# Image values stored in DRAM as 1040-byte stretches without zeros, one output store per text pair, and a new order of each engine's work

### What does this kernel compute?

```python
h = concat([tokenise(x), txt], axis=1)          # 32 sequences: 16 image + 128 text tokens, 192 wide
h = h + attn(layernorm(h), W_Q, W_K, W_V, W_O)  # causal, 12 heads of 64
h = h + moe(layernorm(h), Wr, w1, b1, w2, b2)   # 8 experts, top 2, capacity 864

def attn(r, W_Q, W_K, W_V, W_O):
    Q, K, V = (einsum('hmk,bsm->hbsk', W, r) for W in (W_Q, W_K, W_V))
    soft = softmax((einsum('hbqk,hbsk->hbqs', Q, K) + causal_mask) / sqrt(64))
    heads = einsum('hbqs,hbsv->hbqv', soft, V)
    return einsum('nd,bqn->bqd', W_O, concat_heads(heads))
```

### What was edited?

`vimg_d` becomes a row per image token of three stretches, one for each `r`, of 8 x 65 float16 (1040 bytes): heads 2r, 2r+1 of the two halves, high and low parts. It holds no zeros, so the fill of 4680 KB, its source `zv` and the wait for it go. `store_v` writes 260-byte runs instead of 130-byte runs, with the same 12 DMAs. `load_vi` issues three DMAs, each of 16 rows of 1040 bytes placed at two partition ranges, instead of two of 48 rows of 3120 bytes; the zeros of `vi` stand in SBUF from the start. The probabilities of image tokens (`pi`) go to the partitions that fit. V weights are loaded in natural head order, with one DMA a stretch instead of four, and `v16` is read through `head_of`. A text pair's two output tiles are stored by one DMA. The orders of PE, DVE, ACT, POOL and SyncE are new, both for the repeated step, which now begins about half a step earlier in a pair's work, and for the last step. The number of matmuls is the same.

The orders of PE and SyncE are shown; those of the other three are left out.

```diff
@@ -76,7 +76,7 @@
 
 def build(nc, x, txt, gam, bet, wemb, bemb, wq, wk, wv, wo, wr, w1, b1, w2, b2, out):
     himg_d = nc.dram_tensor("himg_d", (NI * IT, D), F32, kind="Internal").ap()
-    vimg_d = nc.dram_tensor("vimg_d", (NI * IT * 3, 2 * H * (DH + 1)), F16, kind="Internal").ap()
+    vimg_d = nc.dram_tensor("vimg_d", (NI * IT, 3, 8 * (DH + 1)), F16, kind="Internal").ap()
     xg_d = nc.dram_tensor("xg_d", (NE * CAP, ROW), I32, kind="Internal").ap()
 
     with ExitStack() as ctx:
@@ -150,11 +150,8 @@
         nxl = sb("nxl", [P, 2, 3, 3 * XP * 16], F16, early)
         tte = sb("tte", [P, 60, P], F16, early)
         him = sb("him", [P, 4, D], F32, early)
-        zv = sb("zv", [P, 2 * H * (DH + 1)], F16, early)
 
         c_set = sem("c_set")
-        c_zv = sem("c_zv")
-        zvd = sem("zvd")
         ld_x = sem("ld_x")
         ld_gm = sem("ld_gm")
         ld_bt = sem("ld_bt")
@@ -193,7 +190,7 @@
 
         SPLITS = [(0, 0), (1, 1), (2, 0), (3, 1)]
 
-        LDW = [16 * 6, 16 * 12, 16 * 6, 16 * (12 + 4)]
+        LDW = [16 * 3, 16 * 6, 16 * 3, 16 * (12 + 4)]
 
         def split_hi(a, n, what, place):
             a.wait_ge(ld_w[n], LDW[n])
@@ -270,14 +267,9 @@
                             sp.wait_ge(sp_hi, 1)
                             sp.wait_ge(sp_lo, 1)
                         for r, p0, k in KB[what]:
-                            for n, w in ((0, wq), (1, wk)):
+                            for n, w in ((0, wq), (1, wk), (2, wv)):
                                 sp.dma_start(stage[p0:p0 + k, place, n * HD:(n + 1) * HD].rearrange("p (h d) -> p h d", h=H),
                                              w[:, r:r + k, :].rearrange("h m d -> m h d")).then_inc(ld_w[lot], 16)
-                            for g in range(4):
-                                h0 = head_of(3 * g)
-                                sp.dma_start(stage[p0:p0 + k, place, 2 * HD + g * D:2 * HD + (g + 1) * D]
-                                             .rearrange("p (r d) -> p r d", r=3),
-                                             wv[h0:h0 + 5:2, r:r + k, :].rearrange("h m d -> m h d")).then_inc(ld_w[lot], 16)
                     else:
                         sp.wait_ge(sp_hi, 2)
                         sp.wait_ge(sp_lo, 2)
@@ -286,13 +278,10 @@
                             sp.dma_start(stage[p0:p0 + 64, 1, pos // 2 * D:(pos // 2 + 1) * D],
                                          wo[h * DH:(h + 1) * DH, :]).then_inc(ld_w[lot], 16)
                         load192(sp, lambda b, p0, k: wr32[p0:p0 + k, b, :], lambda r, k: wr[r:r + k, :], ld_w[lot])
-                sp.wait_ge(c_zv, 1)
-                sp.dma_start(vimg_d.rearrange("(p a) n -> p a n", p=P), zv[:, :].unsqueeze(1).broadcast_to((P, NI * IT * 3 // P, 2 * H * (DH + 1)))).then_inc(zvd, 16)
                 hv = himg_d.rearrange("(p w) n -> p w n", w=4)
                 sp.wait_ge(e_him, 4)
                 sp.dma_start(hv, him[:, :, :]).then_inc(e_st, 16)
                 sp.wait_ge(e_st, 16)
-                sp.wait_ge(zvd, 16)
                 sp.wait_ge(pref, 16 * (2 * NE + 2))
 
             @block.gpsimd
@@ -308,7 +297,6 @@
                 g.memset(zrow[:, :, :], 0).then_inc(c_set, 1)
                 g.memset(halfc[:, :], -0.5).then_inc(c_set, 1)
                 g.memset(identf[:, :], 0.0).then_inc(c_set, 1)
-                g.memset(zv[:, :], 0.0).then_inc(c_zv, 1)
                 g.wait_ge(c_set, 11)
                 for m in (ident, identf):
                     g.affine_select(out=m[:, :], in_=m[:, :], compare_op=ALU.not_equal, fill=1.0, base=0,
@@ -529,12 +517,12 @@
         xt = sb("xt", [P, 2, 3, 2 * P], F16, att)
         kimg = sb("kimg", [P, 2, 6, NI * IT], F16, att)
         v16 = sb("v16", [P, 2, 2, 2, H, DH + 1], F16, att)
-        vi = sb("vi", [P, 2, 2, 4, 3, DH + 1], F16, att)
+        vi = sb("vi", [P, 2, 3, 2, 4, DH + 1], F16, att)
         nm = sb("nm", [P, 2, 3], F32, att)
         p32 = sb("p32", [P, 2, 3, SEQ], F32, att)
         pp = sb("pp", [P, NPB, 7, P], F16, att)
         ph, pl = pp[:, :, 0:3, :], pp[:, :, 3:6, :]
-        pi = pp[:, :, 6, :].rearrange("p n (t m) -> p n t m", t=2)[:, :, :, 0:3 * IT].rearrange("p n t (c r) -> p n t r c", r=3)
+        pi = pp[:, :, 6, 0:6 * IT].rearrange("p n (r t c) -> p n t r c", r=3, t=2)
         pt = sb("pt", [P, NPB, 7, P], F16, att)
         ri = sb("ri", [P, 6], F32, att)
         a32 = sb("a32", [P, 2, 6, DH], F32, att)
@@ -672,6 +660,10 @@
         def live(p):
             return 0 <= p < NPAIR
 
+        def stored(p):
+
+            return 16 * (p + min(p, NPAIR_A))
+
         def turns(p, u):
 
             return 8 // NPB * p + u // NPB + 1
@@ -758,18 +750,18 @@
                 if u % 2 == 0:
                     wait(pe, "pjl", 10 * p + 7 + u // 2)
                 if g == 0 and isb(p):
-                    wait(pe, f"vil{j}", 16 * 2 * (p - 1))
+                    wait(pe, f"vil{j}", 16 * 3 * (p - 1))
                 z = u % 2 * 195
                 if isb(p):
                     for w in range(2):
-                        pe.matmul(ops[:, z:z + 195], pt[:, u % NPB, 6, :],
-                                  vi[:, j, w, g, :, :].rearrange("p r d -> p (r d)"), start=w == 0, stop=False)
+                        pe.matmul(ops[:, z:z + 195].rearrange("p (r d) -> p r d", r=3), pt[:, u % NPB, 6, :],
+                                  vi[:, j, :, w, g, :], start=w == 0, stop=False)
                 for r in range(3):
                     o = ops[:, z + r * 65:z + (r + 1) * 65]
                     st = not isb(p)
-                    pe.matmul(o, pt[:, u % NPB, r, :], v16[:, q, j, 0, 3 * g + r, :], start=st, stop=False)
-                    pe.matmul(o, pt[:, u % NPB, r, :], v16[:, q, j, 1, 3 * g + r, :], start=False, stop=False)
-                    mm = pe.matmul(o, pt[:, u % NPB, 3 + r, :], v16[:, q, j, 0, 3 * g + r, :], start=False,
+                    pe.matmul(o, pt[:, u % NPB, r, :], v16[:, q, j, 0, head_of(3 * g + r), :], start=st, stop=False)
+                    pe.matmul(o, pt[:, u % NPB, r, :], v16[:, q, j, 1, head_of(3 * g + r), :], start=False, stop=False)
+                    mm = pe.matmul(o, pt[:, u % NPB, 3 + r, :], v16[:, q, j, 0, head_of(3 * g + r), :], start=False,
                                    stop=st or r == 2)
                 mm.then_inc(S["pvd"], 1)
 
@@ -840,42 +832,44 @@
             if s == 1:
                 wait(pe, "init", 1)
             if s < TAIL:
+                pv(2, 0)
+                item(1, 4)
+                pv(2, 1)
+                item(1, 5)
+                router(4)
+                scores(1, 0)
+                merge(3, 0)
+                pv(2, 2)
+                item(1, 6)
+                item(1, 7)
+                pv(2, 3)
+                scores(1, 1)
+                item(1, 8)
                 merge(3, 1)
-                transpose_x(0)
                 item(1, 9)
                 pv(2, 4)
+                count(4)
+                transpose_x(0)
+                scores(1, 2)
                 pv(2, 5)
                 item(0, 0)
                 item(0, 1)
-                scores(1, 2)
-                count(4)
-                item(0, 2)
+                scores(1, 3)
                 pv(2, 6)
                 pv(2, 7)
+                item(0, 2)
                 item(0, 3)
-                scores(1, 3)
                 transpose_r(3)
-                item(0, 4)
-                pv(1, 0)
-                item(0, 5)
-                pv(1, 1)
-                scores(0, 0)
-                router(3)
-                item(0, 6)
-                pv(1, 2)
-                merge(2, 0)
-                pv(1, 3)
-                item(0, 7)
-                item(0, 8)
-                scores(0, 1)
             else:
-                merge(3, 1); pv(2, 4); pv(2, 5); transpose_x(0); count(4); scores(1, 2); item(1, 9); pv(2, 6)
-                item(0, 0); pv(2, 7); item(0, 1); scores(1, 3); item(0, 2); pv(1, 0); pv(1, 1); item(0, 3); pv(1, 2)
-                item(0, 4); pv(1, 3); scores(0, 0); item(0, 5); transpose_r(3); pv(1, 4); item(0, 6); pv(1, 5)
-                router(3); scores(0, 1); scores(0, 2); merge(2, 0); merge(2, 1); pv(1, 6); pv(1, 7); count(3)
-                scores(0, 3); item(0, 7); pv(0, 0); pv(0, 1); item(0, 8); item(0, 9); transpose_r(2); pv(0, 2)
-                pv(0, 3); router(2); merge(1, 0); pv(0, 4); pv(0, 5); merge(1, 1); pv(0, 6); pv(0, 7); count(2)
-                transpose_r(1); router(1); merge(0, 0); merge(0, 1); count(1); transpose_r(0); router(0); count(0)
+                pv(2, 0); item(1, 4); pv(2, 1); item(1, 5); router(4); scores(1, 0); pv(2, 2); pv(2, 3); merge(3, 0)
+                merge(3, 1); item(1, 6); pv(2, 4); scores(1, 1); item(1, 7); item(1, 8); pv(2, 5); item(1, 9)
+                count(4); transpose_x(0); scores(1, 2); pv(2, 6); pv(2, 7); item(0, 0); item(0, 1); scores(1, 3)
+                pv(1, 0); item(0, 2); item(0, 3); pv(1, 1); item(0, 4); transpose_r(3); pv(1, 2); scores(0, 0)
```

(227 more changed lines are left out.)

97 lines of the change are left out of this document (13 added, 84 removed).

### What does the profiler show before the change?

One profiled execution on the slowest core, in us unless ns is written; L12 is line 12 of the kernel. 1 busy time (PEld: TensorE's weight loads), 2 busy tenths in 40 slices (PEclk: granted clock), 3 DMA queues, 4 the chain that ended last, 5 costly groups with the idle time before them and its releaser, 6 DMA issues. The chain is left out here.

```text
span 787.8 us, 21880 instructions
## 1 busy us (share of the span) xinstructions
PE 645.3 (82%) x7947; PEld 519.0 (66%) x7947; DVE 566.7 (72%) x1612; ACT 552.8 (70%) x1347; POOL 509.9 (65%) x613
## 2 busy tenths in 40 slices
PE   2599166759999999999899998896309999999994
PEld 2599144548888777787677786775305767777774
DVE  6875125648899999999899998988554655556651
ACT  1876025759989888898788897885137776677760
POOL 8836222437777888888888888887560544444455
PEclk9899659889999999999999999999758999999998
DMA  9954849999999999999899999999306777665433
GB/s 285 235 157 93 306 138 48 156 116 166 176 189 166 198 188 175 184 178 186 189 189 159 193 177 177 174 192 160 73 15 153 157 155 153 133 105 127 65 35 35
DMA packets 296203, 121.23 MB, mean 154 GB/s; under 512 B 250046, under 2 KB 286635, under 8 KB 295840
## 3 DMA queue, kind: packets, MB, share of 16 engines
q1 hardware_dynamic: 284832, 109.10, 73.0%
q0 software_dynamic: 11264, 10.74, 8.5%
HBM read 40.68 MB, written 28.94 MB: 88 GB/s over the span
## 5 line engine op out<-in xcount | busy, mean ns | idle before, releaser
L1537 POOL TENSOR_TENSOR pp<-p,pp 128x384 f16<-128x384 f32 x144 | 132.4, 920 | 51.0 <-ACT pp L1387 49.9
L1886 POOL DMA_INDIRECT out<-y,tok x56 | 89.3, 1594 | 106.0 <-DVE y L1859 104.8
L700 PE MATMUL pj<-xt,wqkvh 128*128 128x256 f16 x648 | 110.7, 282 | 12.0 <-DVE qk L919 10.2
L1867 DVE TENSOR_TENSOR h<-g,h 128x432 f16<-128x432 f32 x96 | 58.3, 608 | 84.7 <-ACT h L1828 84.3
L919 DVE SCALAR_TENSOR_TENSOR qk<-pj,qk 128x512 f16<-128x512 f32 x108 | 73.1, 677 | 27.5 <-ACT qk L1352 27.1
L1387 ACT ACTIVATE pp<-p 128x384 f16<-128x384 f32 x144 | 79.4, 551 | 16.7 <-DMA pt<-pp 16.6
L700 PE MATMUL pj<-xt,wqkvl 128*128 128x256 f16 x432 | 85.5, 281 | 0.0
L1586 POOL DMA_INDIRECT xg_d<-rows,sli x64 | 66.1, 1032 | 29.1 <-DVE sli L1202 16.4
L1352 ACT ACTIVATE qk<-pj 128x512 f16<-128x512 f32 x108 | 66.5, 615 | 25.6 <-PE pj L700 24.5
L700 PEld LDWEIGHTS pj<-xt,wqkvh 128*128 128x128 f16 x648 | 58.8, 100 | 24.2 <-DVE qk L919 14.6
L1369 ACT ACTIVATE p<-ptp,nm 128x144 f32<-128x144 f32 (+1 forms) x216 | 67.6, 404 | 7.8 <-issue 6.4
(11 more groups left out here) (246 smaller groups left out, 2104.5 us busy)
## 6 DMA issues: line engine op xcount, KB each, us to landing
vi<-vimg_d SPq DMA_DIRECT2D x64, 146.2 KB
stage<-in_L_ffn_w SPq DMA_DIRECT2D x16, 384.0 KB, 5.5
xg_d<-zbuf SPq DMA_DIRECT2D x8, 588.0 KB, 5.8
vimg_d<-zv SPq DMA_DIRECT2D x1, 4680.0 KB, 14.7
stage<-in_L_ffn_w SPq DMA_DIRECT2D x8, 576.0 KB, 4.6
out<-h SPq DMA_DIRECT2D x36, 96.0 KB
stage<-in_L_ffn_w SPq DMA_DIRECT2D x16, 192.0 KB, 5.5
hin<-in_txt SPq DMA_DIRECT2D x16, 192.0 KB
```

The lines of the kernel that those rows point to most:

```text
L700: mm = pe.matmul(bank[:, t * 256:(t + 1) * 256], (wqkvh, wqkvl)[w][:, b, c:c + P], xt[:, q, e, :], start=i == 0, stop=i == 4)
L1537: g.tensor_tensor(pl[:, u % NPB, :, :], p32[:, u % 2, :, IT:SEQ], ph[:, u % NPB, :, :], ALU.subtract).then_inc(S["pll"], 1)
L1867: v.tensor_tensor(h16[:, par, 1, m, c], g32[:, q % 2, :], h16[:, par, 0, m, c], ALU.subtract).then_inc(S["hld"], 1)
L1886: g.indirect_dma_start(out, bass.IndirectOffsetOnAxis(ap=tok[0:n, 1 - par, u, :], axis=0), y2[0:n, 1 - par, u, :], None, compute_op=ALU.ad ...
```

### How long did it take before?

| | us |
|---|---|
| median of 3 runs | 795.43 (795.09 to 797.96) |
| the profiled execution's own time | 789.73 |
| its span | 787.8 |
| PE busy | 645.3 |
| DVE busy | 566.7 |
| ACT busy | 552.8 |
| POOL busy | 509.9 |

### Faster or slower?

The kernel now needs 3.6% more time.

The changed kernel takes 824.15 us (822.65 to 825.03), against 795.26 us for the kernel before: a ratio of 1.0355 (95% interval 1.0325 to 1.0385), so 3.6% slower where about 12 us less were forecast. Its profiled execution spans 821.4 us, against 787.8.

A forecast was written before the change was run, and what follows sets the result against it. Limits were taken to be the image tokens' store and load, then TensorE's waits for probabilities behind stores, then for VectorE. -5.7 - 5 - 1, about -12 us from 795.43, gave 784 us, range 774 to 794.

The forecast's parts named there:

- The zero fill: End of the first block: without the fill the image tokens' store lands at 87.8 us instead of 93.5, everything behind 5.7 us earlier.
- The longer runs of the stores: Start of attention: image values' stores land in half of 10.4 us, cutting TensorE's waits for transposed probabilities by 4 to 6 us.
- The middle: Rest of attention, up to 540 us: new orders counted as -1 us of TensorE's 21 us of waits for VectorE; layout gives nothing.
- The strongest way to the other side: New orders make TensorE wait 1 us longer in each of 16 text pairs' steps: +16 - 11, 800 us; slower given 0.11.
- The last step: End of the kernel: 0 us change, as the chain of routing ahead of the experts keeps its length.

### Why was the prediction wrong?

**The main cause.** The new orders put a tiny VectorE operation, the router's one-hot comparison of 128x32 elements, onto an unbroken row of GpSimd operations. VectorE is held until that row ends: a median of 4.83 us instead of 0.23. TensorE's count of the router stands behind it and behind the residual that follows it on VectorE, and waited 49.8 us, nearly all of it in ten waits of 4.8 to 5.1 us. One added wait that lets GpSimd begin its row only after the comparison, with nothing else changed, took the kernel from 824.15 to 777.47 us and TensorE's waits for the residual from 49.8 to 2.1 us. With the row cut from seven operations to three the hold was 1.80 us; with the comparison 0.6 us earlier it was 5.45 us. In each step looked at it ended with the row. So the cause is shown, and it lies in the orders: the new orders in the old layout took 852.57 us with the same hold, and the new layout in the old orders took 774.12 us without it. The Trainium skill, "SBUF — State Buffer", section "Who interferes with whom", says that a VectorE instruction with two SBUF inputs contends with a GpSimd instruction that reads SBUF. Of VectorE's modes that use two ports the Trainium skill says there that whoever issues first blocks the other for the whole instruction. The trace agrees that VectorE is blocked, and differs in the length: 4.85 us for a row of seven GpSimd instructions, of which the longest is 0.94. Nor did an earlier start help: 0.55 us ahead of the row, but within the indirect DMA before it, the comparison was held all the same.

**The zero fill: right, too small.** The forecast was that without the fill the image tokens' store lands in 5.5 us instead of 11.2 and everything behind starts 5.7 us earlier. The store landed in 2.3 us and the next load was issued at 84.69 instead of 93.91, 9.2 us earlier. The new layout under the old orders gave the same 2.3 us. The 5.5 us came from a load of equal size, which is no measure of this store.

**The longer runs of the stores: right, too small.** Landing was taken to halve and TensorE to wait 4 to 6 us less for the probabilities behind the stores. Landing fell by less than half, from 10.4 to 6.4 us (6.6 with the layout alone, 11.7 with the orders alone), and that wait fell by more, from 16.0 to 7.4. Together the part up to the first text pair's comparison shrank by 18.8 us, where 10.7 were forecast; it shrank by 17.0 with the layout alone, so the new orders have little share in it.

**The middle: the step that failed.** The prediction counted the new orders as -1 us, since TensorE's largest waits there were for VectorE, which empties the projection banks, 21 us in all, and the matmuls stay the same. From the first text pair's comparison to the last it became 50.3 us longer. Those 21 us did fall, to 1.5, but 49 us for the count came in their place; with GpSimd's wait added they were 10.1, so part of the fall was only TensorE being late. The forecast asked which of the known waits an order could move. It did not ask what runs on GpSimd beside each VectorE operation, and left durations as they were. The kernel before had the sign: there the same comparison took up to 1.60 us against a median of 0.23, and a subtraction of 16 elements had a median of 1.11 us against 0.16 at its shortest. The new orders freed that subtraction (a median of 0.16 us after) and put the comparison in its place, beside a longer row. The strongest way to the other side was the right kind, 1 us a step from the orders, but was priced at 16 us and given 0.11: it was 4.8 to 5.1 us in each of ten steps.

**The clock added to it.** TensorE's granted clock, 1.00 from 320 to 400 us before, was 0.92 there after, with a pause of nearly 5 us in each of the ten steps. After the pause of 4.78 us that ends at 339.18 it was 0.53, near the lower of its two levels (1.2 of 2.4 GHz), for 3.3 us, and 1.00 again from 342.5. The 7947 matmuls were busy for 662.5 us instead of 645.3, and for 648.8 with GpSimd's wait added. Of the 50.3 us by which the middle grew, TensorE was idle for about 32 and longer busy for about 18; the new waits of 49.8 us do not simply add, since others shrank. GpSimd's wait took about 36 us of idle time and 12 of busy time out of the middle. So both the loss and its cure are waits and slower matmuls together.

**The last step: about right.** From the last comparison to the end it took 216.3 us instead of 214.2, where no change was forecast.

**What stays open.** A comparison that reads one SBUF tensor and a per-partition scalar was held just as long (4.83 us in the step looked at), and the kernel took 836.15 us. So two tensor inputs are not needed for the hold; which part of that form is held was not tried further. The Trainium skill, in the same section, lists tensor-scalar operations among those that can enter a two-port mode, when their operands meet its conditions, and so contend; the run fits that and cannot tell it from the scalar's read. Whether the new orders without the hold are better than the old ones is not told apart either: 0.9742 with GpSimd's wait and 0.9680 with the old orders, with intervals that overlap. And no run took the hold away while GpSimd's work stayed where it was: the two that tried, the other form of the comparison and its earlier place, kept the hold.

### What carries over to other kernels?

When VectorE and GpSimd share work, an order is not only a question of who waits for whom: look what GpSimd runs back to back where each VectorE operation on SBUF operands falls, and give GpSimd a reason to pause there, a wait if need be. A small operation whose durations lie far apart in the profile is the sign: here 0.18 us at least and 4.83 at the median. When a change bundles a layout and new orders, time each alone: here the layout gave 3.2% and the orders lost 6.6%.

### What did the runs show of the hardware that was not expected?

- A VectorE comparison of 0.18 us was held for 1.80, 4.85 and 5.45 us, by rows of three and seven GpSimd tensor operations and by seven with an indirect DMA ahead. In none of the steps shown did it finish between two operations of the row.
- Beside such a row of seven, a VectorE operation with one operand in PSUM (128x384, 0.55 us) and statistics of an SBUF tensor (0.62 us for two) were not held.
- A store of 384 KB landed in 2.3 us without a fill ahead of it, with the DMA engines 2% busy in the 3.4 us before, and in 11.2 us behind a fill of 4680 KB.
